# Causal mask: block part carried in the stacked K and Q rows, diagonal blocks as 32-column products beside the values products

### What is the reference?

```python
# x: (4, 256, 512); h = 32, kvh = 8, hd = 16
q = (x @ Wq + bq).reshape(b, t, h, hd).transpose(0, 2, 1, 3)
k = (x @ Wk + bk).reshape(b, t, kvh, hd).transpose(0, 2, 1, 3)
v = (x @ Wv + bv).reshape(b, t, kvh, hd).transpose(0, 2, 1, 3)
k = jnp.repeat(k, h // kvh, axis=1)
v = jnp.repeat(v, h // kvh, axis=1)
scores = jnp.einsum('bhqd,bhkd->bhqk', q, k) / sqrt(hd)
scores = scores + jnp.triu(jnp.full((t, t), -jnp.inf), k=1)
attn = jax.nn.softmax(scores, axis=-1)
out = jnp.einsum('bhqk,bhkd->bhqd', attn, v).transpose(0, 2, 1, 3).reshape(b, t, d) @ Wo + bo
x = layernorm(x + out)
# feed-forward: gate and up products (512 -> 1376), silu, clip and truncate to int8,
# down product, clip and truncate to int8
x = layernorm(x + ffn(x))
```

### What does the change do?

The three mask products of a step (512, 256 and 256 columns, 128 x 128) go away. For whole blocks of 32 keys above the diagonal block, seven of the free partitions of each half of KT get rows with MASKED on one block of keys, and the same partitions of QT rows of ones for the queries that come before that block; `key_blocks` and `query_blocks` write them by DMA. Within the diagonal blocks, twelve products of 32 stationary columns (`mask_blocks`) add `later_keys`; they stand behind `scores1` (and the transposes of the maxima), and `pv` now follows them directly, ahead of `second_products` and `scores_t`. The signals that let VectorE reduce a step's scores are now given by `mask_blocks`. GpSimd makes the new rows' sources early and `identity_bf` and `later_keys` later.

```diff
--- before.py
+++ after.py
@@ -56,6 +56,10 @@
     STACKED = [e for e in SEQ if e[1] != V]
     K2, V2 = 6, 7
     UPFRONT = 6
+
+
+    BLK = 32
+    BLOCKS = T // BLK - 1
 
     PIECE_AT = {1: 0, 2: 1, 3: 2, 4: 3}
 
@@ -177,6 +181,9 @@
         o_sum = tile("o_sum", [P, 2, HALF], F32, r_o + 4 * KB)
         vT = tile("vT", [P, HALF], F32, r_o + 2 * KB)
         o_cols = tile("o_cols", [P, 2, HALF], F32, r_oc)
+
+        block_keys = tile("block_keys", [BLOCKS, T], F32, r_oc)
+        block_queries = tile("block_queries", [BLOCKS, T], F32, r_oc + 2 * KB)
         probs = tile("probs", [P, PROBS, 3, REP, P], F32, r_p)
         zeros = tile("zeros", [P, BANK], BF16, r_p)
         w_raw = tile("wqkv_raw", [P, C, QKV], F32, r_k1)
@@ -213,6 +220,8 @@
         raw_in = [sem("raw_in0"), sem("raw_in1")]
         stored = [sem("stored0"), sem("stored1")]
         zeros_set, const_rows, zeroed, consts = sem("zeros_set"), sem("const_rows"), sem("zeroed"), sem("consts")
+        mask_consts = sem("mask_consts")
+        block_rows, block_in, block_q_in = sem("block_rows"), [sem("block_in0"), sem("block_in1")], [sem("block_q_in0"), sem("block_q_in1")]
         kt_zero, qt_zero_dve, qt_zero_pool = sem("kt_zero"), sem("qt_zero_dve"), sem("qt_zero_pool")
         ones_in = [sem("ones_in0"), sem("ones_in1")]
 
@@ -360,6 +369,21 @@
                 for a in range(2):
                     sp.dma_start(KT[half][W4 * a + 3:W4 * a + W4:32, a, :, :].bitcast(F32), ones32[:, :]).then_inc(ones_in[half], 16)
 
+            def key_blocks(half):
+                sp.wait_ge(block_rows, 4)
+                sp.wait_ge(kt_zero, half + 1)
+                for a in range(2):
+                    rows = slice(W4 * a + 7, W4 * a + 4 * BLOCKS + 4, 4)
+                    sp.dma_start(KT[half][rows, a, :, :].bitcast(F32).rearrange("r g (b t) -> r (g b) t", t=T),
+                                 block_keys[:, :].unsqueeze(1).to_broadcast([BLOCKS, 2 * KV, T])).then_inc(block_in[half], 16)
+
+            def query_blocks(k, pairs):
+                n = pairs.stop - pairs.start
+                for a in range(2):
+                    rows = slice(W4 * a + 7, W4 * a + 4 * BLOCKS + 4, 4)
+                    sp.dma_start(QT[rows, pairs, :].bitcast(F32).rearrange("r p (b t) -> r (p b) t", t=T),
+                                 block_queries[:, :].unsqueeze(1).to_broadcast([BLOCKS, 2 * n, T])).then_inc(block_q_in[k], 16)
+
             def maxima(u):
 
                 pairs = slice(4 * (u % 4), 4 * (u % 4) + 4)
@@ -399,17 +423,23 @@
                 sp.dma_start(o_sum[:, ch % 2, :], inverse_sums[ch].unsqueeze(1).to_broadcast([H // 4, HD, HALF])).then_inc(inverse_in, 16)
 
             key_ones(0)
+            key_blocks(0)
+            sp.wait_ge(qt_zero_dve, 1)
+            query_blocks(0, slice(0, 4))
             stack_keys(sp, 0, 1, (0, 2, 1))
             for c in range(C):
                 sp.dma_start(x_raw[1][:, c, :], xT[c * P:(c + 1) * P, HALF:N]).then_inc(x2_in[c], 16)
             stack_keys(sp, 0, 0, (0, 2, 1))
-            for n in range(2, UPFRONT - 1):
+            stack_queries(sp, 2)
+            query_blocks(1, slice(4, H // 2))
+            for n in range(3, UPFRONT - 1):
                 stack_queries(sp, n)
             for i in range(STEPS + LAGV + 1):
                 if i and i % UNIT == 0 and i <= STEPS:
                     maxima(i // UNIT - 1)
                 if i == 6:
                     key_ones(1)
+                    key_blocks(1)
                 if 6 <= i <= 9:
 
                     stack_keys(sp, 5, *((1, (0, 2)), (1, (1,)), (0, (0, 2)), (0, (1,)))[i - 6])
@@ -446,21 +476,36 @@
             nc.gpsimd.memset(ones32[:, :], 1.0).then_inc(const_rows, 1)
             nc.gpsimd.memset(zeros32[:, :], 0.0).then_inc(const_rows, 1)
             nc.gpsimd.memset(KT[0][:, :, :, :].bitcast(F32), 0.0).then_inc(kt_zero, 1)
+            nc.gpsimd.memset(block_keys[:, :], MASKED).then_inc(zeroed, 1)
+            nc.gpsimd.memset(block_queries[:, :], 1.0).then_inc(zeroed, 1)
             nc.gpsimd.memset(identity[:, :], 0.0).then_inc(zeroed, 1)
-            nc.gpsimd.memset(identity_bf[:, :], 0.0).then_inc(zeroed, 1)
-            nc.gpsimd.memset(later_keys[:, :, :], 0.0).then_inc(zeroed, 1)
             pool.wait_ge(zeroed, 3)
-            for m in (identity, identity_bf):
-                nc.gpsimd.affine_select(out=m[:, :], in_=m[:, :], compare_op=ALU.not_equal, fill=1.0, base=0,
-                                        pattern=[[-1, P]], channel_multiplier=1).then_inc(consts, 1)
-            nc.gpsimd.affine_select(out=later_keys[:, :, :], in_=later_keys[:, :, :], compare_op=ALU.is_ge, fill=MASKED,
-                                    base=0, pattern=[[0, REP], [-1, P]], channel_multiplier=1).then_inc(consts, 1)
+
+            nc.gpsimd.affine_select(out=block_keys[:, :], in_=block_keys[:, :], compare_op=ALU.is_ge, fill=0.0, base=-BLK,
+                                    pattern=[[1, T]], channel_multiplier=-BLK).then_inc(block_rows, 1)
+            nc.gpsimd.affine_select(out=block_queries[:, :], in_=block_queries[:, :], compare_op=ALU.is_ge, fill=0.0,
+                                    base=BLK - 1, pattern=[[-1, T]], channel_multiplier=BLK).then_inc(block_rows, 1)
+            nc.gpsimd.affine_select(out=identity[:, :], in_=identity[:, :], compare_op=ALU.not_equal, fill=1.0, base=0,
+                                    pattern=[[-1, P]], channel_multiplier=1).then_inc(consts, 1)
+            pool.wait_ge(block_rows, 2)
+            nc.gpsimd.affine_select(out=block_keys[:, :], in_=block_keys[:, :], compare_op=ALU.is_ge, fill=0.0,
+                                    base=2 * BLK - 1, pattern=[[-1, T]], channel_multiplier=BLK).then_inc(block_rows, 1)
+
+            nc.gpsimd.affine_select(out=block_queries[:, 0:P], in_=block_queries[:, 0:P], compare_op=ALU.is_ge, fill=0.0,
+                                    base=P // BLK - 2, pattern=[[0, P]], channel_multiplier=-1).then_inc(block_rows, 1)
             nc.gpsimd.memset(eps_col[:, :], LN_EPS).then_inc(consts, 1)
             nc.gpsimd.memset(v_ones[:, :, :, 1], 1.0).then_inc(consts, 1)
             for c in range(2, C):
                 pool.wait_ge(w_hi, 3 * C + c + 1)
                 nc.gpsimd.tensor_tensor(wl[:, c, 0:3 * P], by_parity(w_raw, c, 0, 3 * P), wh[:, c, 0:3 * P].bitcast(F32),
                                         ALU.subtract).then_inc(late_w_lo, 1)
+            nc.gpsimd.memset(identity_bf[:, :], 0.0).then_inc(zeroed, 1)
+            nc.gpsimd.memset(later_keys[:, :, :], 0.0).then_inc(zeroed, 1)
+            pool.wait_ge(zeroed, 5)
+            nc.gpsimd.affine_select(out=identity_bf[:, :], in_=identity_bf[:, :], compare_op=ALU.not_equal, fill=1.0, base=0,
+                                    pattern=[[-1, P]], channel_multiplier=1).then_inc(mask_consts, 1)
+            nc.gpsimd.affine_select(out=later_keys[:, :, :], in_=later_keys[:, :, :], compare_op=ALU.is_ge, fill=MASKED,
+                                    base=0, pattern=[[0, REP], [-1, P]], channel_multiplier=1).then_inc(mask_consts, 1)
             nc.gpsimd.memset(QT[:, 4:H // 2, :].bitcast(F32), 0.0).then_inc(qt_zero_pool, 1)
 
             def split_x2(c):
@@ -599,7 +644,7 @@
             def transpose_v(half):
                 pe.wait_ge(v_t, half + 1)
                 if half == 0:
-                    pe.wait_ge(consts, 5)
+                    pe.wait_ge(consts, 3)
                     pe.wait_ge(chunk_lo, 2)
                 else:
                     pe.wait_ge(*reader[0])
@@ -618,7 +663,10 @@
                 if s % HSTEPS == 0:
                     pe.wait_ge(ones_in[half], 32)
                     pe.wait_ge(k_in[1], 96 * (half + 1))
+                    pe.wait_ge(block_in[half], 32)
+                    pe.wait_ge(block_q_in[0], 32)
                 if s % HSTEPS == UNIT:
+                    pe.wait_ge(block_q_in[1], 32)
                     pe.wait_ge(k_in[0], 96 * (half + 1))
 
             def scores0(s):
@@ -627,10 +675,8 @@
                 keys_and_queries(s)
                 if s:
                     pe.wait_ge(max0, s)
-                mm(bank[0][:, :], identity_bf[:, :], later_keys[:, :, :].rearrange("p h k -> p (h k)"), True, False, True)
                 for c in range(2):
-                    last = mm(bank[0][:, c * T:(c + 1) * T], QT[:, pairs_of(s) + c, keys], KT[half][:, :, g, keys], False, c == 1, True)
-                last.then_inc(s0_done, 1)
+                    mm(bank[0][:, c * T:(c + 1) * T], QT[:, pairs_of(s) + c, keys], KT[half][:, :, g, keys], True, False, True)
 
             def scores1(s):
                 half, g, b = at(s)
@@ -639,8 +685,21 @@
                         pe.wait_ge(max1, 2 * s - 1 + c)
                     mm(bank[1 + c][:, :], QT[:, pairs_of(s) + c, b * T + P:b * T + T], KT[half][:, :, g, b * T:b * T + T],
                        True, False, True)
```

(30 more changed lines are left out.)

### What does the profiler show before the change?

One profiled execution on the slowest core, in us unless ns is written; L12 is line 12 of the kernel. 1 busy time (PEld: TensorE's weight loads), 2 busy tenths in 40 slices (PEclk: granted clock), 3 DMA queues, 4 the chain that ended last, 5 costly groups with the idle time before them and its releaser, 6 DMA issues.

```text
span 330.6 us, 5315 instructions
## 1 busy us (share of the span) xinstructions
PE 318.2 (96%) x1896; PEld 244.1 (74%) x1896; DVE 207.3 (63%) x386; ACT 150.0 (45%) x283; POOL 133.1 (40%) x99
## 2 busy tenths in 40 slices
PE   8999999999999969999999999999999999999991
PEld 4876766667666647777788888888888888888891
DVE  6748794765878853869987353535353535366675
ACT  5841265655776848552354523433233322143232
POOL 9767532322457965985130714431443130000000
PEclk9999999999999999999999999999999999999997
DMA  7499326033375572001031222022201000000111
GB/s 222 141 276 320 108 72 212 28 123 145 107 242 182 165 235 95 32 35 63 0 133 59 95 97 95 7 88 95 95 25 71 1 0 0 2 32 32 65 63 64
DMA packets 19278, 32.44 MB, mean 98 GB/s; under 512 B 4408, under 2 KB 6200, under 8 KB 19256
## 3 DMA queue, kind: packets, MB, share of 16 engines
q1 hardware_dynamic: 15864, 25.34, 23.1%
q10 hardware_dynamic: 3392, 6.82, 6.5%
HBM read 17.04 MB, written 2.18 MB: 58 GB/s over the span
## 4 chain that ended last, share of the span: by engine, by line
PE 86%; DMA 4%; SPq 4%; DVE 2%; ACT 2%; issue 1%; POOL 0%; DVEq 0%; ACTq 0%; POOLq 0%
PE bank L538 85%; SPq L291 2%; DMA QT<-max_rows 2%; DMA QT<-first_lo 2%; SPq L404 1%; PE bank L722 1%; ACT x1T_hi L912 1%; PE bank L650 1%; DVE stats L1249 0%; DVE y L1247 0%; ACT first_hi L854 0%; SPq L312 0%; DVE mag L1195 0%; DVE q_int L1244 0%; ACT sign L1010 0%
## 5 line engine op out<-in xcount | busy, mean ns | idle before, releaser
L538 PE MATMUL bank<-x1T_hi,gate_up_hi 128*128 128x512 f32 x176 | 68.7, 390 | 0.0
L538 PE MATMUL bank<-x1T_hi,gate_up_lo 128*128 128x512 f32 x176 | 68.5, 389 | 0.0
L538 PE MATMUL bank<-x1T_lo,gate_up_hi 128*128 128x512 f32 x176 | 68.5, 389 | 0.0
L872 ACT ACTIVATE probs<-bank 128x512 f32<-128x512 f32 x96 | 50.4, 598 | 28.9 <-PE bank L538 28.9
L474 POOL TENSOR_SCALAR_AFFINE_SELECT probs<-probs 128x1024 f32<-128x1024 f32 x32 | 35.9, 1123 | 45.8 <-ACT probs L872 45.8
L496 POOL TENSOR_TENSOR gate_up_lo<-gate_up_raw,gate_up_hi 128x1024 fp32r<-128x1024 f32 x11 | 27.2, 2475 | 64.6 <-ACT gate_up_hi L899 64.6
L1206 DVE TENSOR_TENSOR val<-silu_g,bank 128x512 f32<-128x512 f32 x22 | 15.1, 687 | 55.5 <-PE bank L538 54.4
L1083 DVE TENSOR_REDUCE neg_max<-bank 128x2 f32<-128x512 f32 x64 | 40.9, 679 | 0.0
L980 ACT ACTIVATE sign<-val 128x512 bf16<-128x512 f32 x22 | 13.9, 632 | 57.9 <-DVE val L1206 57.9
L538 PE MATMUL bank<-KT,QT 128*128 128x512 f32 (+1 forms) x128 | 38.7, 408 | 0.0
L538 PEld LDWEIGHTS bank<-x1T_hi,gate_up_lo 128*128 128x128 f32 x176 | 33.0, 188 | 6.9
(11 more groups left out here) (106 smaller groups left out, 515.6 us busy)
## 6 DMA issues: line engine op xcount, KB each, us to landing
gate_up_raw<-w_gate_up SPq DMA_DIRECT2D x9, 512.0 KB, 3.3
QT<-chunk_hi SPq DMA_DIRECT2D x10, 256.0 KB
w_down_raw<-w_down SPq DMA_DIRECT2D x9, 256.0 KB, 3.6
x<-x_tok ACTq DMA_DIRECT2D x4, 512.0 KB, 3.7
out<-y SPq DMA_DIRECT2D x8, 256.0 KB, 2.0
o_raw<-o_cols SPq DMA_DIRECT2D x15, 128.0 KB
wqkv_raw<-w_qkv SPq DMA_DIRECT2D x8, 192.0 KB, 3.5
QT<-chunk_lo SPq DMA_DIRECT2D x5, 256.0 KB
```

Of the source, the lines that this page charges most:

```text
L538: return nc.tensor.matmul(out, lhsT, rhs, start=start, stop=stop, skip_group_check=shared)
L872: nc.scalar.activation(dst, src, ACT.Exp, scale=SCALE).then_inc(exp_done, 1)
```

### How long did it take before?

| | before |
|---|---|
| median of 3 runs | 332.53 us |
| lowest, highest | 330.36, 334.91 us |
| the profiled execution: its own time | 332.31 us |
| its span in the profile | 330.6 us |
| mean granted TensorE clock | 0.995 |

### What was predicted before the run?

The prediction took TensorE to bound the kernel, with the move closing a copy loop: 8 us in 21 steps, near 1 at step 32, 1 to 2 at the start, less about 1, sum 9; forecast 341 us, range 334 to 347.

### Faster or slower?

Slower: a run takes 6.9% more time than it did.

| | before | after |
|---|---|---|
| median | 331.88 us (4 runs, 330.36 to 334.91) | 354.85 us (4 runs, 354.38 to 355.44) |
| span of the profiled execution | 330.6 us | 353.3 us |
| mean granted TensorE clock | 0.995 | 0.978 |

The kernel became slower: the ratio of after to before is 1.0686, with a 95% interval of 1.0625 to 1.0747.

The account below looks back on a forecast made before the run.

Parts of the forecast that it names:

- the term for the start: At the start, block rows queue ahead of queries for which TensorE already waited 0.4 us at step 4: 1 to 2 us more.
- the sum: Whole kernel: 8 us for 21 steps, near 1 at step 32, 1 to 2 at the start, about 1 given back: 9 us.
- The loop of copy and values products: Steady steps: transposed scores, exponentials, ScalarE's copy, values products take 3.2 us, binding in about 21 steps of 2.82 on average.
- The saving: Masks in each step: 0.43 us replaced by twelve products of 0.2 to 0.5; TensorE gains at most 0.2 us a step.
- the forecast of 9: Whole kernel: 9 us slower in all, giving 341 us; slower by over 2% had a chance of 0.70.

### Why was the prediction wrong: the start was mis-sized and one loop was missed?

The direction was right (slower by over 2%), the size was not: 341 us with a range up to 347 was forecast, 354.85 us was measured.

**The main cause: the DMAs of the block rows hold up the start.** The prediction gave them 1 to 2 us. With these DMAs and their waits taken out, the kernel took 343.66 us, 11.2 us less; this is the largest part of the 23 us. The step that failed is the term for the start, mis-sized at least five times. It counted a place in a queue, not how fast seven rows of 1 KB pieces go. Two sets of rows, 336 KB each, are written in the first 43 us. In the trace about 50 GB/s move in most slices while they are written, with three to four tenths of the sixteen DMA engines busy; at that rate 336 KB take 6.9 us by estimate, and at the 185 GB/s that moved from 12 to 22 us without the rows they would take 1.9. DMAs behind them, on the queues of SyncE and of ScalarE, take 3.21 us to issue instead of 1.05. TensorE stands still for 2.5 us at 20 us and for 4.1 us at 40 us. The granted clock, 1.00 before the first standstill, is 0.76 and 0.66 over the stretches of 10 us that begin at 22 and at 42 us, and 0.50, the 1.2 GHz level, from 24 to 27 us; successive 512-column products there start 0.43 us apart instead of 0.23. How much of the 11.2 us the clock took was not separated: the three stretches from 22 to 52 us with a clock below 1.00 (0.76, 0.90, 0.66) lack 6.8 us of full clock, by estimate the most that it can have cost there.

A DMA made sixteen rows high instead of seven kept eight to nine tenths of the engines busy, moved 2.3 times the bytes, and took only 1.3 times as long to issue (5.92 against 4.57 us). So the rows of such a DMA largely go side by side. The Trainium skill, "DMA: Bandwidth & Descriptors", section "Why a DMA increments its semaphore by 16 and not by 1", says that a DMA uses the largest number of engines up to 16 that divides the slowest dimension of both its access patterns, which is 7 for seven rows. By that rule, as an estimate, 7/16 or 0.44 of the engines can be busy; the trace, with three to four tenths for seven rows and eight to nine for sixteen, agrees. What limits the rate was not tried and stays open: the 1 KB pieces, or the few partitions of the source, which went from seven to sixteen with the rows. By estimate each row moves 50/7 = 7.1 GB/s with seven and 90/16 = 5.6 GB/s with sixteen.

**The missed loop: VectorE's.** The prediction took the masks as TensorE's work alone. They also carry the signals for VectorE, which takes the maxima of the scores and thereby frees the PSUM banks. With the masks behind all scores, VectorE's 1.89 us of reductions, what else it has to do, and the next scores come one behind another: 2.67 us a step with nothing else on VectorE, and 2.8 to 3.5, on average 3.04, over four later steps, where the kernel before took 2.81. With the kernel before changed in only this, its large masks moved behind the scores, the time was 341.66 us, 10.6 us over before, and weight loads waited 9.3 us for `neg_max`, the maxima, against 0.7. No term of the sum stood for it.

**The loop of copy and values products: right, but the two loops hide each other.** The prediction put it at 3.2 us a step and 8 to 9 us in all. With the kernel before changed in only this order it was 3.30 us and 9.1 us. In the kernel after, putting the order back gave only 2.7 us, since VectorE's loop then sets a pace of 3.04 us. The slower of the two loops sets the pace of the steps: without the rows, the kernel with both took 343.66 us, 12.3 us over before, not 9.1 + 10.6. From GpSimd's first masking to its last, both loops together cost 9.2 us and the loop of the values products alone 9.1. The other 3.1 us come almost all ahead of the first masking, in steps that hold no values products yet: it starts at 45.2 us with both and at 42.3 with the values products alone moved. With the masks alone moved it starts at 45.3, so this part is the late signals.

**The saving: about right in size, and without effect.** The twelve small products were put at 0.2 to 0.5 us, and TensorE's gain at 0.2 us a step at most. The next product starts 0.13 us after the first of them where it is one of the values products, which have 32 stationary columns too, and 0.23 us after it where it has 128 stationary columns. They stand in place of masks of 0.43 us by estimate (1,024 of the 2,560 columns that took 1.10 us). The Trainium skill, "TensorEngine Tiling (Array Packing)", section "Key Properties", says that different tiles can execute in parallel; the trace agrees, as the 1,024 columns of the twelve would take 0.43 us one behind another. The 0.2 to 0.3 us a step that they save went into waiting for the two loops: with the order put back and without the rows, the kernel with the small products took 341.93 us, and the kernel before with its large masks moved took 341.66.

The account: the order of the values products costs 9.1 us, the late signals, less the saving, 3.1 us more beside it, and the rows 11.2 us. They sum to 23.4 us, against 23.0 between the medians; the kernel before took 331.88 us in the one comparison and 331.06 to 331.41 in the others. Of the 14 us that this is over the forecast of 9, about 10 are the rows and 3 the late signals. The shares hang on the order of taking things out: with the order put back and the rows gone, the late signals alone are left at 10.5 us (341.93 us against 331.41), as much as the large masks moved alone cost.

### What carries over to other kernels?

Before moving a product, ask which signal it carries and which bank's release hangs on it; add up the loop from the release through the other engine and back, with all that this engine does in it, and do the same for every product that waits for a copy. Where two such loops bind, undo both before judging either, as they hide each other. Price a DMA of a few rows by how long one row takes and by what stands behind it in the queues, not by its bytes: here two sets of 336 KB at the start and one of 224 KB later, in DMAs of seven rows, cost 11.2 us with the waits for them.

### What did the runs show of the hardware that was not expected?

- DMAs of seven rows of 1 KB pieces moved about 50 GB/s with three to four tenths of the DMA engines busy, and sixteen rows, read from sixteen partitions instead of seven, about 90 GB/s with eight to nine tenths.
- Such DMAs lengthen the issue of others, also from another engine's queue: one issue by ScalarE took 3.21 us instead of 1.05, and 1.06 again without them.
- Behind twelve bf16 products of 32 stationary columns (four of 128 columns, eight of 64) the next product started 0.13 us after the first of them where it too had 32 stationary columns, and 0.23 us after where it had 128.
- After standstills of TensorE of 2.5 and 4.1 us the granted clock was 0.50, the 1.2 GHz level, from 24 to 27 us and from 44.5 to 48 us; without the rows it stayed at 1.00 from 2 to 62 us.
